# An attention and feed-forward layer on eight cores: the layer norm stage in another order

## The chip, the cores and the metric

The kernel runs on the 8 cores of one Trainium2 chip. Each core computes 1024 of the 8192 rows of the output, and no core writes for another. The metric is the device time of the slowest core in microseconds (us); lower is better. TensorE is the matrix engine (PE in the profile), VectorE is DVE, ScalarE is ACT, GpSimd is POOL, and SyncE is SP; SP and POOL here issue most of the transfers.

## The reference

x is 4 x 2048 x 2048 in f32. One layer norm without scale and shift feeds both an attention with 16 query heads of 128 columns and one shared key/value head, and a gated feed-forward block with 8192 hidden columns:

```python
xn = _layernorm(x, axis=-1)
q = (xn @ Wq).reshape(B, T, 16, 128); k = xn @ Wk; v = xn @ Wv
attn = softmax(where(causal, q k^T / sqrt(128), -inf))
ffn = einsum(silu(einsum(xn, w_gate)) * einsum(xn, w_up), w_down)
x = x + (attn @ v).reshape(B, T, 2048) @ Wo + bo + ffn
```

## The kernel before

**Rows.** Two cores share one of the four sequences. A core owns every second row of it, eight tiles of 128 rows (tiles 0 to 7, `x_own`), for which it computes everything. For keys and values it also needs the other rows, tiles 8 to 15 (`x_oth`). The own tiles stay in `y_sb` as f32, and every product of the output is added there. Tiles 8 to 15 pass through two buffers, `x_st`, which lie in `probsT`; their transposed forms and the key/value weights `wkv_sb` lie in `qaT`, where later the queries stand.

**The layer norm of a tile** is a chain over four engines: `moments(t)` on VectorE (four statistics of 512 columns, one aggregate, one add), `rstd(t)` on GpSimd (a power of one column), `shift(t)` on VectorE, `normalise(t)` on ScalarE (one activation of 2048 columns into `xn_nat`, two buffers), `transposes(t)` on TensorE (16 of them, in two PSUM tiles of eight), and `xnt_out(t)` on VectorE for the first half and on ScalarE for the second. Own tiles go to `xnT`. `keys_values(t)` is 16 products of 128 columns for keys and 16 for values; ScalarE copies both out in `kv_out(t)`.

**Slots.** A slot is one product of 16 matmuls with 512 columns into one of four PSUM banks (`ring`): a gate ("g"), up ("u") or query ("q") block of 128 columns for half of the own rows (`th` 0: tiles 0 to 3, 1: tiles 4 to 7). Two slots share one weight chunk, and six chunks fit in `gu_ring`. Behind each slot `after_group(j)` runs: ScalarE's tanh and a VectorE product for a gate, a VectorE product for an up block, a ScalarE copy for queries. There are 16 feed-forward stages s of 16 slots each, each followed by a `down` phase (32 output tiles of four matmuls; VectorE adds each to `y_sb` at L672). Eight query slots follow the stages that `Q_AFTER` names, and the `wo` phases stand inside the stages that `WO_IN` names. Scores, probabilities and the attention product go in bursts ahead of slots (`burst(j)`), one sub-unit a slot, 192 of them, from slot 24 on.

**Order.** It is written out by hand on each engine, and each engine works in its order, held by semaphores. On TensorE: transposes and keys/values of tiles 0 to 3; then slots 0 to 3 with tiles 4 to 7 between them; slots 4 to 7; then for tiles 8 to 15 transposes, a slot, keys/values; then down 0, eight query slots, stage 1. Slots 0 to 3 have `th` 0, slots 4 to 7 are the same chunks with `th` 1. GpSimd issues the weight chunks between its powers; it then adds the bias to the eight own tiles (L330), and VectorE's first addition of down 0 waits for all eight (`g_bo`, L666). SP issues the eight own tiles, waits for the last, and issues tiles 8 to 15, with the bias's load behind tile 9.

Of the kernel before, what the change touches and what calls it, by code (L numbers as in the profile page):

```python
# [18 lines left out]
NT = 8  # L19
# [14 lines left out]
Q_AFTER = {0: 0, 2: 1, 4: 2, 7: 3}  # L34
WO_IN = {4: 0, 6: 1, 9: 2, 12: 3}
# [45 lines left out]
class Counts:  # L81


    def __init__(self):
# [43 lines left out]
        first = 16 + 8  # L128
# [6 lines left out]
        self.pair_of = {s.pair: s for s in self.subs}  # L135


def build_nc():
# [16 lines left out]
    with contextlib.ExitStack() as ctx:  # L155
# [20 lines left out]
        bo_sb = sbuf("bo_sb", 2048, F32)  # L176
# [17 lines left out]
        wkv_sb = qaT[:, 4096:8192]  # L194

# [40 lines left out]
        def key_tile(t):  # L236
            return 2 * t if t < NT else 2 * (t - NT) + 1
# [8 lines left out]
        g_half, g_rstd, g_bo = sem("g_half"), sem("g_rstd"), sem("g_bo")  # L246
# [16 lines left out]
        def sync_program(E):  # L263
            for t in range(NT):
                E.dma_start(out=x_tile(t), in_=x_own_d[t * 128:(t + 1) * 128, :]).then_inc(d_own[t], 16)
            E.wait_ge(d_own[NT - 1], 16)
            for t in range(NT, 2 * NT):
                if t >= NT + 2:
                    E.wait_ge(a_xn, t - 1)
                E.dma_start(out=x_tile(t), in_=x_oth_d[(t - NT) * 128:(t - NT + 1) * 128, :]).then_inc(d_oth[t % 2], 16)  # L270
                if t == NT + 1:
                    E.dma_start(out=bo_sb[:, :], in_=bo_d).then_inc(d_bo, 16)
            for tt in range(NT):
                E.wait_ge(v_ring, C.freed[C.k_tile["down", 15, tt, 3]][1])
                E.dma_start(out=y_d[tt * 128:(tt + 1) * 128, :],
                            in_=y_sb[:, tt * 2048:(tt + 1) * 2048]).then_inc(d_out, 16)
            E.wait_ge(d_out, 16 * NT)

        def gpsimd_program(E):
# [24 lines left out]
            E.wait_ge(g_half, 1)  # L304
            rstd(0)
            E.wait_ge(d_own[1], 16)
            E.dma_start(out=wkv_sb, in_=wkv_d).then_inc(d_wkv, 16)
            rstd(1)
            rstd(2)
            load_chunk(0)  # L310
            rstd(3)
            load_chunk(1)
            rstd(4)
            load_chunk(2)
            rstd(5)
            load_chunk(3)
            rstd(6)
            rstd(7)
            load_chunk(4)
            load_chunk(5)  # L320
            for t in range(NT, 2 * NT):
                rstd(t)
                if t == NT + 1:
                    load_back(0)
                if t in (NT + 2, NT + 3):
                    load_chunk(t + 4 - NT)
            E.wait_ge(d_bo, 16)
            for tt in range(NT):
                E.wait_ge(a_xn, tt + 1)
                E.tensor_tensor(x_tile(tt), x_tile(tt), bo_sb[:, :], op=ALU.add).then_inc(g_bo, 1)  # L330

            events = [(C.chunk_end[n - N_CHUNK], 0, n) for n in range(8, len(C.chunk))]
            for n in range(1, len(C.back)):
                kind, what = C.back[n - 1]
                events.append((C.k_tile[kind, what, 7, 3] + 1, 1, n))
            for _, which, n in sorted(events):
                if which == 0:
                    load_chunk(n)
                else:
                    load_back(n)  # L340

        def tensor_program(E):
# [19 lines left out]
            def keys_values(t):  # L362
                if t == 0:
                    E.wait_ge(d_wkv, 16)
                E.wait_ge(v_xnt, t + 1)
                E.wait_ge(a_xnt, t + 1)
                src = xnT_tile(t)
                if t:
                    E.wait_ge(a_k, t)
                for dc in range(DC):  # L370
                    mm = E.matmul(score2[:, 0:128], wkv_sb[:, dc * 128:(dc + 1) * 128], src[:, dc, :],  # L371
                                  start=(dc == 0), stop=(dc == DC - 1))
                mm.then_inc(p_k, 1)
                if t:
                    E.wait_ge(a_v, t)
                for dc in range(DC):
                    mm = E.matmul(score2[:, 512:640], src[:, dc, :],  # L377
                                  wkv_sb[:, 2048 + dc * 128: 2048 + (dc + 1) * 128],
                                  start=(dc == 0), stop=(dc == DC - 1))
                mm.then_inc(p_v, 1)  # L380

# [13 lines left out]
            def scores(sub):  # L395
                if sub.n:
                    E.wait_ge(a_exp, sub.n)
                else:
                    E.wait_ge(a_k, 16)
                    E.wait_ge(a_v, 16)  # L400
# [60 lines left out]
            for t in range(4):  # L461
                transposes(t)
                keys_values(t)
            j = 0
            for t in range(4, 8):
                group(j)
                transposes(t)
                keys_values(t)
                j += 1
            for _ in range(4):  # L470
                group(j)
                j += 1
            for t in range(8, 16):
                transposes(t)
                group(j)
                keys_values(t)
                j += 1
            back("down", 0)
            for kind, what in C.phases[2:]:
                if kind == "slots":  # L480
                    for _ in what:
                        burst(j)
                        group(j)
                        j += 1
                else:
                    back(kind, what)

        def scalar_program(E):
# [12 lines left out]
            def kv_out(t):  # L501
                at = key_tile(t) * 128
                E.wait_ge(p_k, t + 1)
                E.copy(kT[:, at:at + 128], score2[:, 0:128]).then_inc(a_k, 1)
                E.wait_ge(p_v, t + 1)
                E.copy(v_sb[:, at:at + 128], score2[:, 512:640]).then_inc(a_v, 1)
# [41 lines left out]
            for t in range(4):  # L548
                xnt_out(t)
                if t < 3:  # L550
                    normalise(t + 1)
                if t:
                    kv_out(t - 1)
            j = 0
            for t in range(4, 8):
                normalise(t)
                kv_out(t - 1)
                after_group(j)
                xnt_out(t)
                j += 1  # L560
            normalise(8)
            kv_out(7)
            for _ in range(4):
                after_group(j)
                j += 1
            for t in range(8, 16):
                xnt_out(t)
                if t < 15:
                    normalise(t + 1)
                after_group(j)  # L570
                kv_out(t)
                j += 1
            for kind, what in C.phases[2:]:
                if kind == "slots":
                    for i in range(len(what)):
                        if i:
                            after_group(j - 1)
                        if j in C.score_at:
                            exps(C.score_at[j])
                        if j in C.av_at:  # L580
                            av_out(C.av_at[j])
                        j += 1
                    after_group(j - 1)

        def vector_program(E):
# [78 lines left out]
            def back(kind, what):  # L664
                if (kind, what) == ("down", 0):
                    E.wait_ge(g_bo, NT)  # L666
# [6 lines left out]

            moments(0)
# [5 lines left out]
            j = 0  # L680
            for t in range(4, 8):
                moments(t + 1)
                shift(t + 1)
                xnt_out(t)
                after_group(j)
                j += 1
            for _ in range(4):
                after_group(j)
                j += 1
            for t in range(8, 16):  # L690
                if t < 15:
                    moments(t + 1)
                    shift(t + 1)
                xnt_out(t)
                after_group(j)
                j += 1
            back("down", 0)
            for kind, what in C.phases[2:]:
                if kind == "slots":
                    for i in range(len(what)):  # L700
                        if j in C.score_at:
                            row_max(C.score_at[j])
                        if j in C.turn_at:
                            pt_out(C.turn_at[j])
                        if i:
                            after_group(j - 1)
                            if j - 1 in C.unit_end_at:
                                normalise(C.unit_end_at[j - 1])
                        j += 1
                    after_group(j - 1)  # L710
                    if j - 1 in C.unit_end_at:
                        normalise(C.unit_end_at[j - 1])
                else:
                    back(kind, what)

# [80 lines left out]
```

## Time and profile before

| | us |
|---|---|
| median of 3 runs | 1897.26 (1896.98 to 2267.62) |
| the profiled execution's own time | 1896.66 |
| its span on the slowest core | 1895.1 |
| spans of the eight cores | 1889.2 to 1895.1 |
| granted clock of TensorE, mean of a core | 0.987 to 0.989 |

The profile is of one execution, on the core whose span is the longest. "Busy" counts the instructions that compute; the idle time stated ahead of a group is that of its engine, with the instruction or transfer that ended it.

### The profile page before, as it was taken

To read this page: it belongs to the slowest core of one execution; us is meant where nothing else is said; L and a number is where in the kernel's file an instruction comes from. 1 tells how busy PE (TensorE), PEld (TensorE's weight loads), DVE (VectorE), ACT (ScalarE), POOL (GpSimd) and SP (SyncE) were. 2 spreads that over 40 slices of the span, in tenths; PEclk is the share of its full clock that TensorE was granted. 3 is DMA by queue.
4 is the path that set the end of the run, shared out by engine and by line. 5 is a ranking of instruction groups with operands and counts; after the bars stand their busy time and mean duration, and the time that the engine had idled before them with its cause. 6 is when DMAs were issued, how large, how long until landed. Compare 5 with 4: busy or idle time off the path is not lost.

```text
span 1895.1 us, 28205 instructions; the slowest of 8 cores (1889.2 to 1895.1 us)
## 1 busy us (share of the span) xinstructions
PE 1798.1 (95%) x9921; PEld 916.7 (48%) x10112; DVE 1047.4 (55%) x1920; ACT 371.7 (20%) x737; POOL 132.1 (7%) x194
## 2 busy tenths in 40 slices
PE   2865899999999999999999999999999999999998
PEld 2543345554555445545545455445555444444444
DVE  3442436655566674676675655676566444534425
ACT  2432022222322113311213132112222000000000
POOL 1006100000000000000000000000000000000000
PEclk9988899999999999999999999999999999999999
DMA  9460643433334315324443333324434344344334
GB/s 249 109 156 23 113 79 55 79 56 68 59 54 79 67 34 96 61 40 73 81 74 58 68 57 62 72 40 73 79 56 78 56 89 74 71 79 78 56 67 178
DMA packets 27782, 146.62 MB, mean 77 GB/s; under 512 B 3200, under 2 KB 3328, under 8 KB 21760
## 3 DMA queue, kind: packets, MB, share of 16 engines
q0 software_dynamic: 23760, 118.50, 35.9%
q1 hardware_dynamic: 3600, 26.22, 4.0%
q8 instruction: 87, 1.43, 0.3%
q14 instruction: 47, 0.39, 0.1%
q10 hardware_dynamic: 288, 0.10, 0.0%
HBM read 254.90 MB, written 8.39 MB: 139 GB/s over the span
## 4 chain that ended last, share of the span: by engine, by line
PE 92%; DMA 2%; POOL 2%; issue 1%; DVE 1%; ACT 1%; DVEq 0%; SPq 0%; ACTq 0%; POOLq 0%
PE ring L390 51%; PE ring L457 29%; PE turn L420 3%; PE score L406 3%; PE avps L432 3%; POOL y_sb L330 2%; DMA probsT<-x_oth 1%; DMA qaT<-wkv_l 1%; PE score L409 1%; PE score L371 1%; DVE ln_st L589 1%; DMA y_sb<-x_own 1%; PE score L377 1%; ACT probs L493 0%; PE turn L358 0%
## 5 line engine op out<-in xcount | busy, mean ns | idle before, releaser
L390 PE MATMUL ring<-xnT,gu_ring 128*128 128x512 bf16 x4469 | 1012.0, 379 | 7.2 <-DVE qaT L602 0.2
L390 PEld LDWEIGHTS ring<-xnT,gu_ring 128*128 128x128 bf16 x4608 | 445.1, 98 | 496.2 <-issue 0.5
L672 DVE TENSOR_TENSOR y_sb<-y_sb,ring 128x512 f32<-128x512 f32 x640 | 436.0, 687 | 130.0 <-PE ring L457 101.1
L457 PE MATMUL ring<-wd_sb,hact 128*128 128x512 bf16 x2012 | 445.5, 381 | 25.8 <-DVE y_sb L672 23.9
L457 PEld LDWEIGHTS ring<-wd_sb,hact 128*128 128x128 bf16 x2048 | 200.7, 98 | 267.6 <-issue 28.0
L535 ACT ACTIVATE probs<-score,stats 128x1024 bf16<-128x1024 f32 (+2 forms) x192 | 171.8, 895 | 640.3 <-DVE stats L626 639.4
L626 DVE TENSOR_REDUCE stats<-score 128x1 f32<-128x1024 f32 (+3 forms) x128 | 131.1, 1024 | 290.6 <-PE score L409 157.1
L516 ACT ACTIVATE gated<-ring 128x512 f32<-128x512 f32 x128 | 76.4, 597 | 511.2 <-PE ring L390 507.0
L618 DVE SCALAR_TENSOR_TENSOR hact<-gated,ring 128x512 bf16<-128x512 f32 x128 | 87.3, 682 | 128.9 <-PE ring L390 128.9
L614 DVE SCALAR_TENSOR_TENSOR gated<-gated,ring 128x512 f32<-128x512 f32 x128 | 87.1, 681 | 125.3 <-ACT gated L516 125.2
L457 PE MATMUL ring<-wd_sb,qaT 128*128 128x512 bf16 x502 | 110.6, 379 | 0.5
L639 DVE COPY probsT<-turn 128x1024 bf16<-128x1024 bf16 (+2 forms) x192 | 106.0, 552 | 8.8 <-PE turn L420 6.9
L420 PE MATMUL turn<-id_sb,probs 128*128 128x128 bf16 x1152 | 95.6, 219 | 0.0
L406 PE MATMUL score<-kT,qaT 128*128 128x512 bf16 (+1 forms) x314 | 92.3, 357 | 0.6
L420 PEld LDWEIGHTS turn<-id_sb,probs 128*128 128x128 bf16 x1152 | 79.4, 98 | 27.0 <-issue 2.8
L629 DVE TENSOR_REDUCE stats<-score 128x1 f32<-128x256 f32 (+3 forms) x64 | 52.8, 825 | 63.5 <-PE score L409 63.5
L457 PEld LDWEIGHTS ring<-wd_sb,qaT 128*128 128x128 bf16 x512 | 50.1, 98 | 60.4
L432 PE MATMUL avps<-probsT,v_sb 128*128 128x256 bf16 x576 | 73.3, 273 | 0.0
L289 POOL DMA_DIRECT2D gu_ring<-wu_l x64 | 34.0, 531 | 484.5 <-PE ring L390 484.5
L289 POOL DMA_DIRECT2D gu_ring<-wg_l x64 | 34.0, 531 | 445.5 <-PE ring L390 411.1
L432 PEld LDWEIGHTS avps<-probsT,v_sb 128*128 128x128 bf16 x576 | 53.7, 98 | 5.3
L406 PEld LDWEIGHTS score<-kT,qaT 128*128 128x128 bf16 x320 | 31.2, 98 | 37.9 <-issue 0.3
(51 smaller groups left out, 582.0 us busy)
## 6 DMA issues: line engine op xcount, KB each, us to landing
gu_ring<-wg_l POOLq DMA_DIRECT2D x64, 512.0 KB, 5.1
gu_ring<-wu_l POOLq DMA_DIRECT2D x64, 512.0 KB, 5.1
wd_sb<-wd_l POOLq DMA_DIRECT2D x16, 2048.0 KB, 15.1
y_sb<-x_own SPq DMA_DIRECT2D x8, 1024.0 KB, 21.5
probsT<-x_oth SPq DMA_DIRECT2D x8, 1024.0 KB, 7.5
gu_ring<-wq_l POOLq DMA_DIRECT2D x16, 512.0 KB, 5.1
wd_sb<-wo_l POOLq DMA_DIRECT2D x4, 2048.0 KB, 15.7
y<-y_sb SPq DMA_DIRECT2D x8, 1024.0 KB, 3.9
```

The source lines that it names most:

```text
L390: mm = E.matmul(out, w[:, dc * 128:(dc + 1) * 128], xnT[:, dc * 1024 + th * 512: dc * 1024 + (th + 1) * 512], start=(dc == 0), stop=(dc == ...
L406: mm = E.matmul(score2[:, lo:hi], qa(sub.head, sub.tk), kT[:, sub.key0 + lo: sub.key0 + hi], start=True, stop=not diagonal)
L420: mm = E.transpose(turn[:, q8 * 128:(q8 + 1) * 128], prob(sub)[:, q8 * 128:(q8 + 1) * 128], id_sb[:, :])
L432: mm = E.matmul(avps[:, 0:256], v_sb[:, jt * 128:(jt + 1) * 128], pair_T(pair)[:, jt, :, :], start=(jt == 0), stop=(jt == n - 1))
L457: mm = E.matmul(out, lhs, wd_sb[:, i * 2048 + es * 512: i * 2048 + (es + 1) * 512], start=(i == 0), stop=(i == 3))
L516: E.activation(gated[:, (n - 1) % 2 * 512:((n - 1) % 2 + 1) * 512], ring[k % N_RING], AF.Tanh, scale=0.5).then_inc(a_tanh, 1)
L535: E.activation(prob(sub), score2[:, 0:sub.cols], AF.Exp, bias=negm(sub), accum_out=zsum(sub)).then_inc(a_exp, 1)
L614: E.scalar_tensor_tensor(buf, buf, 1.0, ring[k % N_RING], ALU.add, ALU.mult).then_inc(v_ring, 1)
L618: E.scalar_tensor_tensor(hact[:, hq * 1024 + th * 512: hq * 1024 + (th + 1) * 512], buf, 0.5, ring[k % N_RING], ALU.mult, ALU.mult).then_i ...
L626: E.reduce_max(negm(sub), score2[:, 0:sub.cols], axis=AX.X, negate=True).then_inc(v_max, 1)
L639: E.tensor_copy(pair_T(sub.pair)[:, j0:j0 + n, sub.hh, :], turn[:, 0:sub.cols].rearrange("p (jt q) -> p jt q", q=128)).then_inc(v_pt, 1)
L672: E.tensor_add(ysl, ysl, ring[k % N_RING]).then_inc(v_ring, 1)
```

## The change

- **TensorE.** Keys and values of the own tiles leave the start. The first eight slots are cut into parts: `part(j, lo, hi)` is slot j for tiles lo to hi - 1 alone. Parts stand between the transposes of tiles 0 to 7. The own keys and values come as two blocks of four tiles in slots 9 and 11 (`own_keys_values`; keys with 512 columns). Tiles 8 to 15 are taken at slots 8, 10, ..., 22, so tiles 12 to 15 come in stage 1, behind down 0.
- **GpSimd.** The first weight chunk is issued when tile 0 has landed, a further one behind each power; the key/value weights come behind the power of tile 4; the first down weights behind that of tile 7. The powers of tiles 8 to 15 stand among the later chunk loads. The bias adds are gone.
- **Bias.** VectorE adds it in stage 14, one tile behind every second slot. It is loaded when the last attention product is done, into `probsT`.
- **Later phases.** The query slots come one stage later (`Q_AFTER`), the `wo` phases too (`WO_IN`), and the scores begin at slot 40 instead of 24.
- **ScalarE and VectorE** get their orders to match.

The diff, cut to what the text speaks of:

```diff
-Q_AFTER = {0: 0, 2: 1, 4: 2, 7: 3}
-WO_IN = {4: 0, 6: 1, 9: 2, 12: 3}
+Q_AFTER = {1: 0, 3: 1, 5: 2, 8: 3}
+WO_IN = {5: 0, 7: 1, 10: 2, 13: 3}
+
+
+OTH_AT = {8 + 2 * i: NT + i for i in range(NT)}
+OWN_KV_AT = {9: 0, 11: 1}
+
+BIAS_IN = 14
...
-        first = 16 + 8
+        first = 16 + 16 + 8
...
+        late = [j for j, sl in enumerate(self.slots) if sl[0] != "q" and sl[1] == BIAS_IN]
+        self.bias_at = {late[2 * tt + 1]: tt for tt in range(NT)}
...
+        bo_sb = probsT[:, 0:4096].bitcast(F32)
...
+            E.wait_ge(p_av, len(C.pair_of))
+            E.dma_start(out=bo_sb, in_=bo_d).then_inc(d_bo, 16)
...
+            E.wait_ge(d_own[0], 16)
+            load_chunk(0)
             rstd(0)
-            E.wait_ge(d_own[1], 16)
+            load_chunk(1)
+            rstd(1)
+            load_chunk(2)
+            rstd(2)
+            load_chunk(3)
+            rstd(3)
+            load_chunk(4)
+            rstd(4)
             E.dma_start(out=wkv_sb, in_=wkv_d).then_inc(d_wkv, 16)
...
             rstd(5)
-            load_chunk(3)
+            load_chunk(5)
             rstd(6)
...
-            E.wait_ge(d_bo, 16)
-            for tt in range(NT):
-                E.wait_ge(a_xn, tt + 1)
-                E.tensor_tensor(x_tile(tt), x_tile(tt), bo_sb[:, :], op=ALU.add).then_inc(g_bo, 1)
...
+            load_back(0)
...
+            for j, t in OTH_AT.items():
+                events.append((C.k_slot[j - 2] + 1, 2, t))
...
+            def own_keys_values(j):
+                kv_free(C.kv_n[j])
+                half = OWN_KV_AT[j]
+                for dc in range(DC):
+                    mm = E.matmul(score2[:, 0:512], wkv_sb[:, dc * 128:(dc + 1) * 128],
+                                  xnT[:, dc * 1024 + half * 512: dc * 1024 + (half + 1) * 512],
+                                  start=(dc == 0), stop=(dc == DC - 1))
...
+            def part(j, lo, hi):
...
+                if lo == base:
+                    E.wait_ge(d_gu[n % N_CHUNK], 16 * (n // N_CHUNK + 1))
+                    bank_free(k)
+                E.wait_ge(v_xnt, hi)
+                E.wait_ge(a_xnt, hi)
...
+                if j in OTH_AT:
+                    keys_values(j)
+                if j in OWN_KV_AT:
+                    own_keys_values(j)
+
+            transposes(0)
+            transposes(1)
+            part(0, 0, 2)
+            part(1, 0, 2)
+            transposes(2)
+            transposes(3)
+            part(0, 2, 4)
+            part(1, 2, 4)
+            part(2, 0, 4)
+            transposes(4)
+            part(3, 0, 4)
+            transposes(5)
+            for j in range(4, 8):
+                part(j, 4, 6)
+            transposes(6)
+            transposes(7)
+            for j in range(4, 8):
+                part(j, 6, 8)
+            for j in range(8, 16):
+                slot(j)
             back("down", 0)
+            j = 16
...
-                if t < 3:
-                    normalise(t + 1)
...
+                normalise(t + 1)
+            after_group(0)
+            xnt_out(4)
+            normalise(5)
+            after_group(2)
+            xnt_out(5)
+            normalise(6)
+            xnt_out(6)
+            normalise(7)
+            xnt_out(7)
+            after_group(4)
+            after_group(6)
+            normalise(8)
+
+            def after_slot(j):
                 after_group(j)
-                xnt_out(t)
...
+                if j in C.kv_n:
+                    kv_out(j)
+                if j in OTH_AT and OTH_AT[j] < 2 * NT - 1:
+                    normalise(OTH_AT[j] + 1)
...
+            def bias(tt):
+                if tt == 0:
+                    E.wait_ge(d_bo, 16)
+                E.tensor_add(x_tile(tt), x_tile(tt), bo_sb).then_inc(v_bo, 1)
+
+            def after_slot(j):
+                after_group(j)
+                if j in OTH_AT and OTH_AT[j] < 2 * NT - 1:
+                    moments(OTH_AT[j] + 1)
+                    shift(OTH_AT[j] + 1)
+                if j in C.unit_end_at:
+                    normalise(C.unit_end_at[j])
+                if j in C.bias_at:
+                    bias(C.bias_at[j])
+
...
+            after_group(0)
+            after_group(1)
+            moments(5)
+            shift(5)
+            xnt_out(4)
+            after_group(2)
+            after_group(3)
+            moments(6)
+            shift(6)
+            xnt_out(5)
+            moments(7)
+            shift(7)
+            xnt_out(6)
+            xnt_out(7)
+            for j in range(4, 8):
                 after_group(j)
...
+            moments(8)
+            shift(8)
```

Above, the last two pieces are ScalarE's and VectorE's orders. In `slot(j)` the burst comes first, then `transposes(OTH_AT[j])`, then the slot's product.

## Rows read from the trace of the kernel before

**Rows 1.** The page, part 1: busy us, share of span, instructions
```profile
PE 1798.1 (95%) x9921; PEld 916.7 (48%) x10112; DVE 1047.4 (55%) x1920; ACT 371.7 (20%) x737; POOL 132.1 (7%) x194
```

**Rows 2.** Stretches A:B: length, busy (count) per engine, PE clock, DMA share, GB/s
```profile
9.00:30.00 21.00, 2.66 (x24) 2.45 (x25) 9.81 (x22) 6.38 (x4) 2.88 (x5) 1.00 1.00 270
30.00:50.00 20.00, 13.21 (x136) 12.82 (x134) 7.62 (x17) 6.65 (x8) 2.19 (x4) 0.74 0.95 263
50.00:80.00 30.00, 24.00 (x241) 16.18 (x243) 16.40 (x35) 15.14 (x20) 3.82 (x7) 1.00 0.54 108
110.00:150.00 40.00, 26.86 (x252) 19.19 (x255) 17.27 (x36) 15.19 (x18) 3.27 (x6) 0.83 0.75 190
150.00:195.00 45.00, 18.61 (x179) 11.99 (x180) 8.00 (x17) 8.07 (x11) 37.84 (x13) 0.79 0.00 1
...
1730.00:1785.00 55.00, 54.74 (x251) 24.95 (x255) 13.85 (x21) 4.18 (x7) 4.22 (x8) 1.00 0.61 105
```

**Rows 3.** Chain that ended last, 0 to 220 us: start, length, what
```profile
13.89 14.96 DMA qaT<-wkv_l
...
105.61 18.75 DMA probsT<-x_oth
...
167.18 26.77 POOL y_sb L330 x6
```

**Rows 4.** Timeline of PE: start, length, line, out<-in, form, count, idle before
```profile
17.23 1.01 PE L358 MATMUL turn<-id_sb,probs 128*128 128x128 bf16 x8 [17.23 <-ACT probs L493]
...
37.19 1.86 PE L371 MATMUL score<-xnT,qaT 128*128 128x128 bf16 x16 [3.40 <-ACT kT L504]
...
129.60 1.86 PE L371 MATMUL score<-qaT 128*128 128x128 bf16 x16 [11.49 <-DVE qaT L602]
...
138.45 1.06 PE L371 MATMUL score<-qaT 128*128 128x128 bf16 x16
...
144.58 1.06 PE L371 MATMUL score<-qaT 128*128 128x128 bf16 x16
...
146.37 0.61 PE L358 MATMUL turn<-id_sb,probs 128*128 128x128 bf16 x8
...
194.94 26.90 PE L457 MATMUL ring<-wd_sb,hact 128*128 128x512 bf16 x110 [23.86 <-DVE y_sb L672]
221.68 27.79 PE L390 MATMUL ring<-xnT,gu_ring 128*128 128x512 bf16 x125
249.30 0.27 PE L406 MATMUL score<-kT,qaT 128*128 128x256 bf16 x1
```

**Rows 5.** Timeline of all engines around tiles 5 and 10, same columns
```profile
56.99 0.61 PE L358 MATMUL turn<-id_sb,probs 128*128 128x128 bf16 x8
57.25 0.60 ACT L516 ACTIVATE gated<-ring 128x512 f32<-128x512 f32 x1 [3.16 <-PE ring L390]
...
58.14 1.01 ACT L498 COPY xnT<-avps 128x1024 bf16<-128x1024 bf16 x1 [0.29 <-PE avps L358]
...
105.44 0.58 ACT L516 ACTIVATE gated<-ring 128x512 f32<-128x512 f32 x1
...
106.12 0.69 DVE L614 SCALAR_TENSOR_TENSOR gated<-gated,ring 128x512 f32<-128x512 f32 x1 [2.23 <-ACT gated L516]
...
106.73 2.46 DVE L589 BATCH_NORM_STATS2 ln_st<-probsT 128x6 f32<-128x512 f32 x4
...
111.01 2.10 ACT L493 ACTIVATE probs<-probsT,ln_st 128x2048 bf16<-128x2048 f32 x1 [2.81 <-DVE ln_st L598]
```

**Rows 6.** Tile y_sb, 0 to 200 us: ns min/median/max, starts; landing times
```profile
L330 POOL TENSOR_TENSOR y_sb<-y_sb,bo_sb x8: 4488/4490/4521, 158.2 to 189.4; 128x2048 f32<-128x2048 f32 x8
...
DMA to landing us min/median/max: 8.2/21.5/34.9
```

**Rows 7.** The page, part 5: down additions on VectorE
```profile
L672 DVE TENSOR_TENSOR y_sb<-y_sb,ring 128x512 f32<-128x512 f32 x640 | 436.0, 687 | 130.0 <-PE ring L457 101.1
```

## What the change does to the time: the prediction

> **What bounds the kernel now.** I read the page first [rows 1]: TensorE is busy for 1798.1 of 1895.1 us, so only 97 us can be won by order alone, beside what a lower clock costs. The table of stretches [rows 2] shows where they lie: TensorE works 2.66 of 21 us, then 13.21 of 20, 24.00 of 30, 26.86 of 40 and 18.61 of 45. Everything that the change can win lies ahead of 250 us. The chain in order of time [rows 3] names the holders: 14.96 us of the keys-and-values weights' transfer, 18.75 us of an x tile's transfer, and 26.77 us of GpSimd's bias adds (L330) just ahead of the first down product. TensorE's timeline [rows 4] gives the unit costs and the two ends that I count between: first transpose at 17.23, the eight q slots from 221.68 to 249.30.
>
> **Unit costs at the full clock**, from [rows 4]. A whole gate/up/q slot (16 matmuls of 512 columns): 27.62/8 = 3.45 us. Keys and values of one tile: 144.58 to 146.37 = 1.79. Keys and values, transposes and a slot together: 138.45 to 144.58 = 6.13, so the transposes of a tile are 6.13 - 3.45 - 1.79 = 0.89. A half-width part goes by the same column count, 1.73. Eight tiles of keys and values from TensorE's side cost the same before and after (own keys 2 x 3.45, own values 8 x 0.89 = 14.0 against 8 x 1.79 = 14.3), so no work is removed. Down 0 is 128 matmuls of 0.216: 27.7.
>
> **What one tile's chain costs** [rows 5]. From the end of a slot whose result frees VectorE: tanh starts 0.3 later (56.99 to 57.25), VectorE's product 0.7 behind it (105.44 to 106.12), statistics 0.6 behind that (106.73), the ScalarE normalisation 4.28 behind those (111.01) and 2.10 long, TensorE's transposes 0.24 later: 8.2 us; behind an up slot, with no tanh, 7.6. ScalarE's copy of a transposed tile starts 1.15 us after the transposes (56.99 to 58.14) and takes 1.01; products on that tile follow 0.24 later.
>
> **The clock** [rows 2, 4]. After idle stretches TensorE runs at 1.2 GHz: 16 matmuls of 128 columns take 1.86 us at 37.19 and 129.60 against 1.06. The granted clock is 0.74 in 30 to 50, where TensorE stood for 3.4 us at 37.19, and 1.00 in 50 to 80, where it worked 24 of 30 us. One return costs 129.60 to 138.45 = 8.85 against 6.13, 2.7 us; behind the bias stall 112 matmuls take 26.7 instead of 24.2, 2.6 us.
>
> **The change, by a schedule from these rows** (us of the span; each step starts at its last input).
> - *Opening.* Tile 0 is as before. Keys and values no longer stand ahead of tile 1's transposes: transposes 0 at 17.23 at half clock, copy 2.0 later, 1.01 long, normalisation 1 of 2.10, so transposes 1 at 22.4, again at half clock, copied by 25.4. Slots 0 and 1 over tiles 0 and 1: 25.6 to about 30.8. Transposes 2 to 31.7. Transposes 3 wait for ScalarE (copy 2, then normalisation) until 35.2. Parts 2 to 4 of slots 0 and 1 start at 38.4, at half clock first, and end at 44.5; slot 2 48.0; transposes 4 48.9; slot 3 52.4; transposes 5 53.3.
> - *New wait A.* VectorE now does the products of slots 2 and 3, and statistics 6, ahead of copy 5. The product of slot 3 is over at 54.3, statistics and shift 6 at 58.4, copy 5 at 59.1: TensorE stands from 53.3 to 59.3, 6.0 us, and the clock falls (2.7).
> - Slots 4 to 7 over tiles 4 and 5: 4 x 1.73 + 2.7, to about 69.1. Transposes 6, ScalarE's copy and normalisation 7 in a row, transposes 7, copy: *wait B*, 5 us, next parts at 75.95. They end at 83.0.
> - *New wait C.* Statistics 8 stand behind the products of slots 4 to 7 on VectorE, and transposes 8 ahead of slot 8: 83.0 + 7.6 = 90.5, 7.5 us and a clock return of 2.7.
> - Slots 8 to 15 with tiles 8 to 11 and both own key/value blocks (7.0 each): 90.5 + 8.8 + 3.45 + 7.0 gives 109.8, then 6.13 + 3.45 + 7.0 gives 126.4, covering the chain of tiles 9 and 10. Transposes 11 have 1.79 + 3.45 of cover against 8.2: 3.0 us of wait. Slot 15 ends at 148.5.
> - Down 0 has its inputs at once, without the bias: the 23.86 us stall and its 2.6 us [rows 4] are gone. Ends 176.2.
> - Slots 16 to 23 with tiles 12 to 15: pairs of 12.5, 11.9, 12.5 and 9.6 us (three waits: 3.0, 2.3, 3.0), so 222.8.
>
> At 222.8 the new order has done 24 slots, 16 tiles of transposes, keys and values, and down 0. The old one has that at 249.30. **Gain 26.5 us.** As a check: that work is 153.3 us at full clock, so 78.8 us were lost before and 52.3 are after.
>
> **Transfers.** Weight chunks now start at about 10 us, ahead of the x tiles' end. Of the 270 GB/s of [rows 2] the keys-and-values weights (1.05 MB in 14.96 us, [rows 3]) took 70 and left the x tiles 200, 5.2 us a tile; with tile 1 in at 13.9, tiles 2 to 7 land near 19, 24, 29, 35, 40, 45, and are wanted near 19, 24, 32, 45, 54, 59. Landing of the last took 34.9 before [rows 6]. Chunks 0 and 1 in turn land at about 19 and 27, for 25.6 and 29. Cost 0; bounds 0 and 3 us, the latter when x gets half of the 270 GB/s of [rows 2], 7.8 us a tile, so that tile 7 comes at about 60 and chunk 1 late. The Trainium skill (DMA: Bandwidth & Descriptors, Queues, rings and completion order) has each DMA engine take turns between its queues, packet by packet; this would make it the upper bound, 3 us more; the shares that I took from the row lie on the kinder side. The x tiles 8 to 15 need up to 18.75 us to land [rows 3]; each is issued a slot pair or more ahead of its reader (tile 15, the closest, 17 us), cost 0, or 2 if the longest landing repeats there. Down weights are issued near 63 and wanted at 148.
>
> **Bias on VectorE.** Eight 128x2048 f32 adds. No row shows one; 4 x 687 ns [rows 7] = 2.75 us is the nearest, GpSimd's 4.49 [rows 6] the ceiling, ScalarE's 2.10 for one such tile [rows 5] the floor. They lie in stage 14, behind every second product, in 3.45 us slots where VectorE works 13.85 of 55 us and TensorE 54.74 [rows 2]. Seven are hidden. The eighth stands behind the last product: the first down add starts 3.6 us after the last slot while four free banks cover 3.46, so with the add's own 0.69 about 0.8 us are lost (0.2 to 2.6 by the bounds). The Trainium skill (VectorE: DVE Perf Modes, Why tensor_tensor can't do 2x_2P or 4x) puts f32 adds of two tensors at one element a cycle, an estimate of 2.1 us, which would lower the 0.8 to 0.2. The bias transfer waits for the last attention product, some 20 slots ahead of its use, hidden.
>
> **Moved attention.** Scores start 16 slots later and end at slot 236 of 288; TensorE is dense there and after, before and after. The SP queue has only the outputs behind the bias load. Cost 0. GpSimd's small powers (L301) stand between chunk loads in an order in which none waits for a later slot: 0.
>
> **Sum.** 1896.66 - 26.5 + 0.8 = 1871.0 against the profiled run's own time (span 1895.1); the median of the runs shown is 0.6 above it: **1872 us**, 1.3% faster.
>
> **Rivals.**
> 1. *The stage gains more, over 2%.* The short waits of tiles 11, 13, 14 and 15 (11.3 together) or waits A and C (13.5), with the clock returns (5.4), are absent, because VectorE and ScalarE run further ahead than my schedule has it. Without short waits and returns: 1872 - 16.7 = 1855. For it: the clock stayed up with 6 us of pauses in 50 to 80 [rows 2]. Against: both program orders put the statistics behind a product. Chance 0.10.
> 2. *The clock stays low.* If the pauses of 5 to 7.5 us keep TensorE at 1.2 GHz from 59 to the end of down 0 at 176, some 93 us of work double and swallow about 15 us of waits: +78, less the 5.4 counted, 1945, slower than before by 2.5%. It decides from 26 us of such work on. For it: 0.74 in 30 to 50. Against: after the 23.86 us stall the clock was back within 3 us of loss. Chance 0.04.
> 3. *The early weights starve the tiles and the short pauses cost a return each.* 3 + 4 x 2.7 = 14: 1886. Chance 0.14.
> 4. *The bias stall goes but its time reappears as waits for x tiles*, as the 18.75 us one did before: +19, 1891. Issue against use above speaks against it. Chance 0.04.
> The forecast itself: 0.68.
>
> **Numbers.** The likeliest case is 1872, with 5 us about it for the phase of the clock and 3 for the transfers. The range, 1858 to 1887, takes in case 3 and leaves out 1, 2 and 4, 0.18 together. A measurement of this kernel tells about 2% (38 us) from no change. Faster by more than that needs under 1859.3: 0.10. Slower by more: 0.04. Within: 0.86.
>
> **What would show it.** Right: no wait for L330 ahead of down 0; down 0 beginning near 148 and slot 24 near 223; TensorE idle 6 us for copy 5, 7 to 8 us ahead of transposes 8, and 2 to 3 us ahead of transposes 11, 13, 14, 15; VectorE adds of 2 to 2.8 us near the end with TensorE dense. Wrong: chunk or x transfers as releasers ahead of 150 us, a granted clock under 0.8 past 100 us, or lost time behind 250 us.

## The result, and the profile after

| | before | after |
|---|---|---|
| median, us | 1897.76 | 1879.99 |
| ratio after to before | | 0.9905, 95% interval 0.9887 to 0.9923 |
| the profiled execution's own time | 1896.66 | 1879.87 |
| its span on the slowest core | 1895.1 | 1878.3 |

The change takes 17.8 us off, 0.9%. I had forecast 1872 us, 25.8 us off: within the range and on the right side, and 8 us too much. In some executions cores ran slower at a lower granted clock (6 of the 11 of *statistics ahead* below took 1885 to 1888 us, as against 1862, and the cause is open); the times given are those of the other executions, but the intervals of *statistics ahead* and of *the same and tile 3* take some of the slow ones in and so do not back the times beside them.

The page, parts 1 and 4 (the chain that ended last, by line), of the changed kernel:

```profile
PE 1817.1 (97%) x10112; PEld 921.8 (49%) x10112; DVE 1064.5 (57%) x1928; ACT 371.9 (20%) x725; POOL 96.8 (5%) x186
...
PE ring L443 51%; PE ring L510 29%; PE turn L473 3%; PE avps L485 3%; PE score L459 3%; PE ring L428 2%; ACT probs L559 1%; DVE ln_st L663 1%; PE score L462 1%; PE turn L373 1%; PE avps L373 0%; DMA y_sb<-x_own 0%; PE score L411 0%; PE score L404 0%; POOL ln_st L320 0%
```

GpSimd's bias line is gone from the chain, and with it its 2% of the span. TensorE's busy time rose from 1798.1 [rows 1] to 1817.1 us, for the same work in 10112 matmuls. A part of the rise is only in the records (9921 matmuls were recorded before, all 10112 after): from 300 to 1700 us, where TensorE works without a pause in both, 1392.2 us are counted as busy before and 1399.9 after. The rest is slower work, which the timeline shows.

TensorE's timeline of the changed kernel, the pauses and what followed them. Columns as in [rows 4]; L373 are the transposes, L428 the parts, L443 whole slots, L391 and L395 keys and values, L510 the down product:

```profile
58.33 9.53 PE L428 MATMUL ring<-xnT,gu_ring 128*128 128x256 bf16 x64 [5.65 <-DVE xnT L676]
67.70 0.61 PE L373 MATMUL turn<-id_sb,probs 128*128 128x128 bf16 x8
...
72.14 0.61 PE L373 MATMUL turn<-id_sb,probs 128*128 128x128 bf16 x8 [3.38 <-ACT probs L559]
...
74.44 9.99 PE L428 MATMUL ring<-xnT,gu_ring 128*128 128x256 bf16 x64 [1.25 <-ACT xnT L564]
92.15 1.01 PE L373 MATMUL turn<-id_sb,probs 128*128 128x128 bf16 x8 [7.72 <-ACT probs L559]
...
140.50 0.61 PE L373 MATMUL turn<-id_sb,probs 128*128 128x128 bf16 x8 [2.85 <-ACT probs L559]
...
141.40 5.30 PE L443 MATMUL ring<-xnT,gu_ring 128*128 128x512 bf16 x16
146.54 1.06 PE L391 MATMUL score<-qaT 128*128 128x128 bf16 x16
...
148.32 3.62 PE L443 MATMUL ring<-xnT,gu_ring 128*128 128x512 bf16 x16
151.78 27.79 PE L510 MATMUL ring<-wd_sb,hact 128*128 128x512 bf16 x128
...
192.88 5.30 PE L443 MATMUL ring<-xnT,gu_ring 128*128 128x512 bf16 x16
...
205.59 0.61 PE L373 MATMUL turn<-id_sb,probs 128*128 128x128 bf16 x8 [2.16 <-ACT probs L559]
...
219.86 0.69 PE L373 MATMUL turn<-id_sb,probs 128*128 128x128 bf16 x8 [2.84 <-ACT probs L559]
...
227.66 27.57 PE L443 MATMUL ring<-xnT,gu_ring 128*128 128x512 bf16 x127
```

Read the brackets first. The waits are where the schedule had them: 5.65 us for VectorE's copy of tile 5 (I had 6.0), 7.72 ahead of transposes 8 (7.5), and 2.85, 2.84, 2.16 and 2.84 ahead of transposes 11, 13, 14 and 15 (3.0, 3.0, 2.3, 3.0). Wait B is 3.38 at 72.14 and 1.25 at 74.44, 4.6 together (5). Down 0 starts at 151.78 with no wait. Then read the lengths. The slot at 141.40 is the first behind a wait of 2.85 us and takes 5.14 us to the start of the next group at 146.54, where the slot at 148.32 takes 3.46. The same holds at 192.88 and, in rows left out here, behind the waits of 205.59 and 219.86. On other cores the slow stretch begins a little sooner and takes in the transposes, so both have to be counted: transposes and slot take 4.35 us where there was no wait, and 5.8 to 6.0 us behind each of the four waits on each of the eight cores, 1.4 to 1.7 us more. The parts at 74.44 take 9.8 us (to the modelled end of the last, less 0.17) for 6.9 us of work, 2.9 us more; on five other cores it is 1.4 us. The parts at 58.33 take 9.4 for 6.9. Slot 24 starts at 227.66 + 3.45 = 231.1, where I had 222.8: these 8.3 us are the miss.

The granted clock agrees. The table of stretches of the changed kernel (columns as in [rows 2]), with the slow slot as a stretch of its own:

```profile
9.00:30.00 21.00, 7.83 (x56) 6.30 (x57) 13.70 (x30) 9.38 (x6) 5.04 (x9) 1.00 1.02 266
...
50.00:80.00 30.00, 19.72 (x148) 14.57 (x146) 10.06 (x20) 9.58 (x8) 2.15 (x4) 0.78 0.83 173
80.00:110.00 30.00, 22.28 (x176) 14.56 (x175) 10.16 (x20) 8.00 (x9) 3.27 (x6) 0.82 0.64 117
...
141.40:146.50 5.10, 5.10 (x19) 1.96 (x17) 0.72 (x2) 1.01 (x1) 0.00 (x0) 0.67 0.97 299
...
195.00:231.00 36.00, 31.00 (x220) 17.27 (x219) 10.75 (x21) 8.89 (x12) 2.25 (x4) 0.89 0.33 74
```

Ahead of 110 us TensorE works more in the opening than before (7.83 of 21 us against 2.66 in [rows 2]) and less in 50 to 80 (19.72 against 24.00). The granted clock is 0.78 in 50 to 80, where the old order had 1.00 [rows 2], 0.82 in 80 to 110, and 0.89 in 195 to 231. In the slow slot alone it is 0.67: TensorE works all of it, and for a part of it at 1.2 GHz.

The bias on VectorE, from that engine's and TensorE's timeline at the end of stage 14 (L751 is the bias, L746 the down addition):

```profile
1762.80 2.28 DVE L751 TENSOR_TENSOR y_sb<-y_sb,probsT 128x2048 f32<-128x2048 f32 x1
...
1765.26 4.38 DVE L746 TENSOR_TENSOR y_sb<-y_sb,ring 128x512 f32<-128x512 f32 x7 [0.17 <-DVE y_sb L751]
1766.09 6.20 PE L510 MATMUL ring<-wd_sb,hact 128*128 128x512 bf16 x28 [0.62 <-DVE y_sb L746]
```

One add takes 2.28 us. TensorE's only wait for it is the 0.62 us at 1766.09.

### The profile page after: what moved, and what is told of

It reads as the page before. It is cut to its first block, busy times and chain, and to the rows that moved or that the text cites. A ratio compares the mean times of both kernels' runs of the same rounds, so it can differ in the third digit from the quotient of the medians.

```text
span 1878.3 us, 28365 instructions; the slowest of 8 cores (1874.6 to 1878.3 us)
## 1 busy us (share of the span) xinstructions
PE 1817.1 (97%) x10112; PEld 921.8 (49%) x10112; DVE 1064.5 (57%) x1928; ACT 371.9 (20%) x725; POOL 96.8 (5%) x186
## 4 chain that ended last, share of the span: by engine, by line
PE 95%; ACT 2%; DVE 1%; issue 1%; DMA 0%; POOL 0%; DVEq 0%; ACTq 0%; POOLq 0%
PE ring L443 51%; PE ring L510 29%; PE turn L473 3%; PE avps L485 3%; PE score L459 3%; PE ring L428 2%; ACT probs L559 1%; DVE ln_st L663 1%; PE score L462 1%; PE turn L373 1%; PE avps L373 0%; DMA y_sb<-x_own 0%; PE score L411 0%; PE score L404 0%; POOL ln_st L320 0%
## 5 line engine op out<-in xcount | busy, mean ns | idle before, releaser
L443 PE MATMUL ring<-xnT,gu_ring 128*128 128x512 bf16 x4480 | 1010.4, 381 | 0.0
L443 PEld LDWEIGHTS ring<-xnT,gu_ring 128*128 128x128 bf16 x4480 | 434.5, 98 | 486.1 <-issue 10.7
L746 DVE TENSOR_TENSOR y_sb<-y_sb,ring 128x512 f32<-128x512 f32 x640 | 435.3, 687 | 101.2 <-PE ring L510 99.4
L510 PE MATMUL ring<-wd_sb,hact 128*128 128x512 bf16 x2048 | 444.8, 379 | 0.6 <-DVE y_sb L746 0.6
L510 PEld LDWEIGHTS ring<-wd_sb,hact 128*128 128x128 bf16 x2048 | 200.3, 98 | 242.5 <-issue 1.1
L510 PE MATMUL ring<-wd_sb,qaT 128*128 128x512 bf16 x512 | 111.2, 379 | 0.0
L473 PE MATMUL turn<-id_sb,probs 128*128 128x128 bf16 x1152 | 95.6, 219 | 0.1
L510 PEld LDWEIGHTS ring<-wd_sb,qaT 128*128 128x128 bf16 x512 | 50.1, 98 | 60.4
L373 PE MATMUL turn<-id_sb,probs 128*128 128x128 bf16 x128 | 11.0, 236 | 46.1 <-ACT probs L559 46.1
```

The costliest lines, as they stand in the source:

```text
L443: mm = E.matmul(out, w[:, dc * 128:(dc + 1) * 128], xnT[:, dc * 1024 + th * 512: dc * 1024 + (th + 1) * 512], start=(dc == 0), stop=(dc == ...
L473: mm = E.transpose(turn[:, q8 * 128:(q8 + 1) * 128], prob(sub)[:, q8 * 128:(q8 + 1) * 128], id_sb[:, :])
L510: mm = E.matmul(out, lhs, wd_sb[:, i * 2048 + es * 512: i * 2048 + (es + 1) * 512], start=(i == 0), stop=(i == 3))
L746: E.tensor_add(ysl, ysl, ring[k % N_RING]).then_inc(v_ring, 1)
```

## The experiments

Each is timed against the kernel before on the same chip. That kernel took 1897.2, 1897.7 and 1898.6 us on the three chips used, so the last column is good to about 1 us:

| kernel | us | ratio to before, 95% interval | against the changed kernel |
|---|---|---|---|
| changed | 1880.0 | 0.9905 (0.9887 to 0.9923) | |
| old order, bias on VectorE | 1873.0 | 0.9872 (0.9850 to 0.9893) | -7.0 |
| the same, down weights earlier | 1861.0 | 0.9799 (0.9776 to 0.9822) | -19.0 |
| changed, short waits filled | 1873.6 | 0.9874 (0.9856 to 0.9891) | -6.4 |
| changed, short waits half filled | 1872.8 | 0.9860 (0.9836 to 0.9883) | -7.2 |
| changed, tile 8 early | 1868.8 | 0.9850 (0.9832 to 0.9868) | -11.2 |
| changed, statistics ahead | 1862.3 | 0.9874 (0.9828 to 0.9919), see above | -17.7 |
| changed, four reorderings | 1841.1 | 0.9696 (0.9673 to 0.9719) | -38.9 |
| the same and tile 3 | 1841.3 | 0.9761 (0.9669 to 0.9853), see above | -38.7 |
| changed, down weights late | 1879.3 | 0.9897 (0.9877 to 0.9917) | -0.7 |

**1. The bias alone, in the old order.** Its load moves too, from behind x tile 9 to the end, as in the change.

```diff
-                E.tensor_tensor(x_tile(tt), x_tile(tt), bo_sb[:, :], op=ALU.add).then_inc(g_bo, 1)   # GpSimd
+                E.tensor_add(x_tile(tt), x_tile(tt), bo_sb).then_inc(v_bo, 1)                        # VectorE, stage 14
```

> The kernel before with one part of the change: the bias is added by VectorE in stage 14, everything else in the old order. Theory: the whole gain of the change is the bias stall (23.86 us and 2.6 us of clock return), and the new order of the layer norm loses some 8 us of it; so this one lands at 1897.8 - 26.5 + 0.6 = 1872 us, ahead of the changed kernel at 1880. Rival: the new order brings gain of its own (keys and values off the start, no 18.75 us transfer wait) and the bias stall only hid part of the queue loads behind it; then this one stays above 1880 us.

Measured: 1872.7 and 1873.3 us. The whole change is worth 17.8 us, and this one part of it 24. So the other parts together cost about 7 us; which of them, this run does not say. In its trace (TensorE's timeline) the down product starts unhindered, and the longest wait behind 30 us is the one for tile 10:

```profile
131.31 1.87 PE L371 MATMUL score<-qaT 128*128 128x128 bf16 x16 [12.28 <-DVE qaT L602]
...
169.13 27.79 PE L457 MATMUL ring<-wd_sb,hact 128*128 128x512 bf16 x125
```

**2. Work without use in the short waits.** Ahead of the transposes of tiles 11, 13, 14 and 15 TensorE does 14 matmuls of 384 columns into a PSUM region that nobody reads; nothing else is changed.

```diff
+                if j in (14, 18, 20, 22):
+                    kv_free(C.kv_n[j])
+                    for _ in range(14):
+                        E.matmul(score2[:, 128:512], id_sb[:, :], xnT[:, 0:384], start=True, stop=True)
```

> The changed kernel, with 14 matmuls of 384 columns whose result nobody reads in each of the four short waits ahead of the transposes of tiles 11, 13, 14 and 15 (2.3 us of work in waits of 2.2 to 2.9 us). Theory: the slot behind each wait takes 5.1 instead of 3.45 us because TensorE stood still; kept at work it returns to 3.45 us: 4 x 1.7 = 6.8 us less, 1880 - 6.8 = 1873 us, with the starts of the transposes unmoved. Rival: the slow slot comes from the copies and the statistics that run beside it; then its 5.1 us stays and the time stays at 1880.

Measured: 1873.6 us, 6.4 less. TensorE's timeline around tile 11:

```profile
136.36 2.44 PE L519 MATMUL score<-xnT,id_sb 128*128 128x384 bf16 x14
139.38 0.61 PE L373 MATMUL turn<-id_sb,probs 128*128 128x128 bf16 x8 [0.57 <-ACT probs L563]
...
140.26 3.62 PE L443 MATMUL ring<-xnT,gu_ring 128*128 128x512 bf16 x16
143.72 1.06 PE L391 MATMUL score<-qaT 128*128 128x128 bf16 x16
```

The transposes still wait for ScalarE (0.57 us are left of the pause), but the slot behind them takes 3.46 us (140.26 to 143.72), not 5.14. The stretch of this slot in the table of stretches:

```profile
140.30:143.60 3.30, 3.30 (x19) 1.53 (x17) 0.69 (x2) 1.01 (x1) 0.00 (x0) 1.00 0.96 251
```

The granted clock is 1.00, where it was 0.67. ScalarE (1.01 us), VectorE (0.69) and the DMA engines (0.96) are as busy beside it as they were beside the slow slot, so the rival falls, and busy DMA engines do not explain it either: what made the slot slow was that TensorE had stood still.

**3. Half as much filling**, 7 matmuls instead of 14.

> As the run that filled the four short waits with 14 idle-result matmuls (1873.6 us), with 7 of them, so that TensorE still stands 1.0 to 1.7 us ahead of the transposes. Theory: pauses of that size cost no clock return, as the pauses of 1.1 to 1.7 us between tiles in the old order's trace did not: again 1873.6 us, slots behind at 3.45. Rival: what counts is any pause, in proportion: half of the 6.8 us comes back, 1877.

Measured: 1872.8 us, the same as with full filling.

```profile
137.28 1.30 PE L519 MATMUL score<-xnT,id_sb 128*128 128x384 bf16 x7
140.29 0.61 PE L373 MATMUL turn<-id_sb,probs 128*128 128x128 bf16 x8 [1.71 <-ACT probs L563]
...
141.18 3.62 PE L443 MATMUL ring<-xnT,gu_ring 128*128 128x512 bf16 x15
144.64 1.06 PE L391 MATMUL score<-qaT 128*128 128x128 bf16 x16
```

A pause of 1.71 us stands ahead of the transposes, and the slot takes 3.46 us all the same, as it does behind the other three pauses (1.0 to 1.7 us) and on all eight cores. The pause of 2.85 us in the changed kernel cost 1.7 us on top of itself; one of 1.71 costs only itself.

**4. Tile 8 early.**

```diff
+            moments(8)
+            shift(8)
             for j in range(4, 8):
                 after_group(j)
-            moments(8)
-            shift(8)
```

with `normalise(8)` and `rstd(8)` moved to match.

> The changed kernel with statistics, power and normalisation of tile 8 moved ahead of the products of slots 4 to 7 on VectorE and ScalarE. Theory: the 7.7 us wait ahead of transposes 8 and its clock return of about 2.7 us vanish: 1880 - 10.4 = 1870 us. Rival: tile 8 has not landed by then or the queue of copies 7 grows, the wait moves ahead of the parts of slots 4 to 7: less than 4 us gained.

Measured: 1868.8 us, 11.2 less, where 10.4 were expected: wait and clock return both go. Transposes 8 follow the parts directly at 82.72:

```profile
74.44 8.45 PE L430 MATMUL ring<-xnT,gu_ring 128*128 128x256 bf16 x64 [1.25 <-ACT xnT L566]
82.72 0.61 PE L375 MATMUL turn<-id_sb,probs 128*128 128x128 bf16 x8
```

The length of a pause does not settle alone whether a return follows. The four short waits are still there, 2.2 to 2.9 us long, but of the 32 cases (four waits, eight cores) 8 have no return behind them here, and 4 in experiment 9, where the changed kernel has one in all 32. What else decides is not shown.

**5. Statistics of the next tile ahead of the slot's product** (tiles 9 to 15), on ScalarE and VectorE:

```diff
 def after_slot(j):
     after_group(j)
-    if j in OTH_AT and OTH_AT[j] < 2 * NT - 1:
-        moments(OTH_AT[j] + 1)
-        shift(OTH_AT[j] + 1)
...
                     if j in OTH_AT:
                         xnt_out(OTH_AT[j])
+                        if OTH_AT[j] < 2 * NT - 1:
+                            moments(OTH_AT[j] + 1)
+                            shift(OTH_AT[j] + 1)
```

> The changed kernel with the statistics and the normalisation of tiles 9 to 15 taken right behind the copy of the tile before, ahead of that slot's product instead of behind it. Theory: the four short waits (10.7 us) and their four clock returns (6.8 us) vanish: 1880 - 17.5 = 1862.5 us. Rival: the x tiles of the other rows land too late for it (7.6 us in the middle, up to 19 each), VectorE then stands for them with the slot's product behind it, and half of the gain or more is gone: 1871 or above.

Measured: 1862.3 us, 17.7 less, 17.5 expected. TensorE's timeline around tile 11 has no bracket any more, and no slow slot (of the other three waits, 0.3 us is left):

```profile
137.37 0.61 PE L373 MATMUL turn<-id_sb,probs 128*128 128x128 bf16 x8
...
138.27 3.62 PE L443 MATMUL ring<-xnT,gu_ring 128*128 128x512 bf16 x16
141.72 1.06 PE L391 MATMUL score<-qaT 128*128 128x128 bf16 x16
```

**6. Four reorderings together**: the two above; `moments(6)`, `shift(6)`, `xnt_out(5)` ahead of `after_group(2)` and `(3)` on VectorE; `normalise(7)` ahead of `xnt_out(6)` on ScalarE.

> The changed kernel with four reorderings together: tile 8 ahead of the products of slots 4 to 7; statistics of tiles 9 to 15 ahead of the slot's product; statistics 6 and copy 5 ahead of the products of slots 2 and 3; normalisation 7 ahead of copy 6. Theory (waits and their clock returns add up): 10.4 + 17.5, and 3.7 for the wait of copy 5, and 2.5 + 1.5 to 2.9 for the wait of transposes 7: 1880 - 37 = 1843 us, under 1860 in any case. Rival: once these waits are gone the x tiles' landing (the last own tile came at 51.9 us) or the weight chunks set the pace, and less than two thirds of it comes: 1855 or above.

Measured: 1840.9 to 1842.3 us, 38.9 less than the changed kernel (37 expected) and 3.0% faster than the kernel before. This is the best of all. Its waits, TensorE's rows of the table of who waited for whom, 0 to 250 us (engine, line, releaser: us in total, times, longest), and those of the changed kernel ahead of them:

```profile
PE turn L373 <- ACT probs L559: 46.1, 9, 17.6
PE ring L428 <- DVE xnT L676: 5.6, 1, 5.6
PE ring L428 <- ACT xnT L564: 3.7, 3, 1.2
```

```profile
PE turn L375 <- ACT probs L561: 23.6, 4, 16.7
PE ring L430 <- ACT xnT L566: 3.7, 3, 1.2
PE ring L430 <- DVE xnT L678: 1.6, 1, 1.6
PE turn L375 <- DVE xnT L678: 0.5, 1, 0.5
```

46.1 + 5.6 + 3.7 = 55.4 us of waits became 29.4, 26.0 less, and 16.7 of what is left is the time ahead of the first transposes. The other 12.9 of the 38.9 us are the clock's, and the two timelines bear it out: what the groups ahead of slot 24 take beyond their time at the full clock adds up to 18.5 us in the changed kernel and 6.2 here, 12.3 less. Of the 6.2, 4.4 stand in the opening, ahead of 47 us, and 1.7 behind two pauses shorter than any that cost something before:

```profile
53.57 7.15 PE L430 MATMUL ring<-xnT,gu_ring 128*128 128x256 bf16 x64 [1.65 <-DVE xnT L678]
...
62.10 0.61 PE L375 MATMUL turn<-id_sb,probs 128*128 128x128 bf16 x8 [0.50 <-DVE xnT L678]
...
64.71 8.81 PE L430 MATMUL ring<-xnT,gu_ring 128*128 128x256 bf16 x64 [1.25 <-ACT xnT L566]
```

The parts at 64.71 take 8.65 us to the next transposes for 6.9 us of work, those at 53.57 take 6.98. Three of the eight cores have this last return, five have none. So pauses of 1.71 us and below, free in experiment 3, are not free everywhere.

**7. Tile 3 normalised ahead of copy 2**, on top of experiment 6.

> The kernel of the four reorderings, and ScalarE normalises tile 3 ahead of the copy of tile 2. Theory: transposes 3 move up by about 2.5 us and parts 2 to 4 of slots 0 and 1 with them, 2 us less than the kernel of the four, 1841 us, if own tiles 5 to 7 have landed by then. Rival: the landing of own tiles 6 and 7 (48 to 52 us) becomes the bound behind it and nothing is gained: 1843.

Measured: 1840.8 and 1841.8 us, no gain that can be told. The transposes of tile 3 do move up, from 35.74 to 32.69, but the parts behind them hardly do, from 38.04 to 37.43:

```profile
32.69 0.61 PE L375 MATMUL turn<-id_sb,probs 128*128 128x128 bf16 x8 [0.50 <-DVE xnT L683]
...
37.43 8.59 PE L430 MATMUL ring<-xnT,gu_ring 128*128 128x256 bf16 x48 [3.39 <-DVE xnT L683]
```

Neither theory had the reason: VectorE's copy of tile 3 stands behind statistics 4 in its order, and TensorE waits 3.39 us for it. The chain moved from one engine to the other.

**8. The old order, with the bias on VectorE and the down weights issued earlier.**

```diff
             load_chunk(5)
+            load_back(0)
             for t in range(NT, 2 * NT):
                 rstd(t)
-                if t == NT + 1:
-                    load_back(0)
```

> The kernel before with the bias on VectorE in stage 14 (1872.7 us) and one more move: the first down weights (2 MB) are issued behind chunk 5 near 71 us instead of at 103 us, where they ran beside x tile 10. Theory: the 12.3 us wait of TensorE for tile 10 in that run (19.5 us to land) comes from sharing the DMA engines with the down weights; without them tile 10 lands in about 8 us, the wait and its clock return of 2.7 us vanish: 1872.7 - 15 = 1858 us, so the old order of the layer norm with two small moves beats the changed kernel by 22 us. Rival: tile 10 is late because it is issued late, behind the normalisation of tile 8, whatever runs beside it: at most 4 us.

Measured: 1861.0 us, 12 less than experiment 1 (15 expected). Landing of tiles 8 to 15 (tile view, min/median/max) in experiment 1 and here:

```profile
DMA to landing us min/median/max: 4.6/8.0/19.5
```

```profile
DMA to landing us min/median/max: 6.0/7.6/12.8
PE score L370 <- DVE qaT L601: 8.8, 7, 1.8
```

The longest landing falls from 19.5 to 12.8 us, and no wait of TensorE for VectorE's copy is longer than 1.8 us, where it was 12.3. The seven such waits sum to 8.8 us, against 17.4 us in five. The wait of 12.3 us went, but three pauses of 1.3, 0.5 and 1.8 us came in its place, which is about the 3 us that did not come.

**9. The changed kernel with the down weights late**, where the old order had them.

> The changed kernel with its first down weights issued where the old order had them, behind the power of tile 9 (near 104 us instead of 61.7). Theory: in the new order an x tile is wanted a slot pair or more after its issue, so a landing of up to 20 us beside the down weights stays covered and they land by 125 us, ahead of down 0 at 152: 1880 us, unchanged within 1 us. Rival: the earlier down weights are a part of the change that carries it, as in the old order where moving them brought 12 us: 1885 or above, with TensorE or VectorE waiting for x tile 10 or 11.

Measured: 1879.3 us, no change. Tiles 8 to 15 do land later, at up to 19.2 us against 12.5:

```profile
DMA to landing us min/median/max: 8.1/10.4/19.2
```

The new order wants each of them so long after its issue that it does not matter. The same 2 MB transfer costs 12 us in one order and nothing in the other.

## Why the prediction was right or wrong

**The time, 1872 against 1880.** The forecast gain of 26.5 us equals the bias stall with its clock return (23.86 + 2.6), so the rest of the new order was put at net 0: its new waits eat what it wins. Experiment 1 gives 24 us for the first side, 2 less than forecast. The rest costs 7 us, and that is the larger part of the miss.

**The term that was mis-sized: the clock returns.** I put one return of 2.7 us behind wait A, one behind wait C, and none behind wait B or the four short waits. The prediction gives no reason for the none; the nearest that it has is that the clock stayed up with 6 us of pauses in 50 to 80 [rows 2]. Those pauses were 1.35 to 1.66 us long, the longest here (TensorE's timeline of the kernel before):

```profile
67.35 1.05 PE L371 MATMUL score<-xnT,qaT 128*128 128x128 bf16 x16 [1.66 <-ACT xnT L498]
```

Behind the next longer one, 3.4 us at 37.19, [rows 4] show the half clock. The four short waits lie between these two, where no row spoke, and I took the kind end. Wait B does not: the sum has it at 5 us, longer than the pause at 37.19, so its missing return goes against a row of the prediction's own. The trace shows 1.7 us behind each of the four short waits and 2.9 behind wait B on the profiled core: 9.6 us that the sum has at nothing. That this is more than the 8.3 us by which slot 24 is late is luck: the other steps came 1.3 us sooner than the schedule, in part because the return at 38 us and those behind waits A and C took 2.3 to 2.5 us and not 2.7. Experiment 2 takes the returns away from the short waits (6.4 us), and experiment 3 bears out the reading of the pauses below 1.7 us in these places. My rival 3 had this half of the truth (4 x 2.7 us) beside a starving of the tiles that did not come, and put it at 1886.

**Unit costs and waits.** Right to a few tenths: the chain of 8.2 us behind a gate slot and 7.6 behind an up slot gave 3.0 and 2.3 us of wait, measured 2.85 and 2.16. The profile of one order was enough to size the seven waits of another within 0.4 us.

**Down 0 and the bias.** Right: no stall ahead of down 0; one wait of 0.62 us in stage 14 (0.8 forecast). The add is 2.28 us, below the nearest row's 2.75. The Trainium skill's one element a cycle for such an add (VectorE: DVE Perf Modes, The perf-mode tier table) gave the estimate of 2.1 us, which was nearer.

**Transfers.** The cost was near 0 as said, but the landing was not as said. I gave the x tiles 200 GB/s and the last own tile 45 us; it had landed at 51.9, when SP issued the next. The DMA view of the changed kernel, 9 to 52 us (queue: packets, MB, share of 16 engines):

```profile
q1 hardware_dynamic: 958, 6.92, 51.2%
q0 software_dynamic: 835, 3.55, 50.7%
```

The x tiles (q1) and the weights (q0) each had half of the engines' time: the x tiles got 6.92 MB in 43 us, 161 GB/s, 6.5 us a tile. The prediction had 5.2 us a tile as its figure and 7.8 as its upper bound; the measured 6.5 lies between. The Trainium skill's rule of turns by packet (DMA: Bandwidth & Descriptors, Queues, rings and completion order) fits the two equal shares of this row. It cost next to nothing, since the tiles were wanted later still: behind tile 0, VectorE's only waits for an own tile are 0.22 us for tile 1 and 0.60 for tile 3.

**The rivals.** Rival 1 (over 2%) needed the short waits or waits A and C gone, with their returns; they were all there. Rival 2 (the clock stays low) did not come: each return was over within one slot or two. Rival 4, waits for x tiles, did not come, and experiment 9 shows how far from it the order is: even landings of 19.2 us stay covered.

**Moved attention and later phases**: nothing is lost behind 250 us. Of the table of who waited for whom in the changed kernel, 240 us to the end, this is the only row of TensorE's matmuls:

```profile
PE ring L510 <- DVE y_sb L746: 0.6, 1, 0.6
```

## What to carry to other kernels

Where several engines work in orders written out by hand, put the link of the chain that the bottleneck waits for ahead of work that only has to be done some time: statistics ahead of the slot's product gave 17.7 us, and four such swaps 38.9, twice what the change itself gave. Price a pause of TensorE with its aftermath: here pauses of 2.2 to 2.9 us mostly cost 1.4 to 1.7 us more, and shorter ones mostly nothing more, so filling a part of a pause can be worth more than that part. Take both as likely and not as certain, since the same pauses came out otherwise on some cores (experiments 4, 6 and 9). And take a change apart before keeping it: here the bias alone beat the whole.

## What I had not expected

A pause that is shorter than the ones behind which the trace of the kernel before shows a low clock can already lower the clock for a part of one slot (141.40: 5.14 us, granted clock 0.67), and useless matmuls that shorten it from 2.85 to 1.71 us pay for themselves (experiment 3). Nor had I expected that the same pause costs a return on one core and none on another.
